# Rows of the expert tiles loaded by SyncE from a row number in a register, where GpSimd gathered them by index

### What is the reference?

```python
logits = xf @ gate_w + gate_b                      # 3125 x 8
probs = softmax(logits)
top2_vals, top2_idx = top_k(probs, 2)
cw = zeros((N, 8)).at[arange(N)[:, None], top2_idx].add(top2_vals)
for w1, bb1, w2, bb2, we in experts:               # w1 256 x 512, w2 512 x 256
    h = gelu(xf @ w1 + bb1)
    acc = acc + we[:, None] * (h @ w2 + bb2)
out = x + acc
```

### What does the change do?

SyncE reads the first row of the tile into a register and loads 128 consecutive rows from there. The waits on the sends move from GpSimd to SyncE, which has two loads of biases (`b1rows`) in the same place of its program; the wait on `s_p2` ahead of tile 0 is 4 * NB - 1 where it was 4 * NB - 2. The limit of six tiles ahead is gone; that of the ring of eight buffers stays. The second pass's loads are no longer tied to GpSimd's step 19.

```diff
@@ sync_program
             e.wait_ge(s_p2, 4 * NB - 1)
             e.dma_start(b1rows[:, 0:early * H], b1_along[0:early * H].partition_broadcast(P)).then_inc(s_b1_rows, 16)
+            e.wait_ge(s_row_ids, 1)
+            for b in range(8):
+                e.wait_ge(s_sent[b], 16 * TOP * len(range(b, FIRST, 8)))
+            for t in range(4):
+                sync_gather(e, t)
             e.wait_ge(s_p2, 4 * NB)
             e.dma_start(b1rows[:, early * H:], b1_along[early * H:].partition_broadcast(P)).then_inc(s_b1_rows, 16)
+            for t in range(4, FTILES):
+                sync_gather(e, t)
+            e.wait_ge(s_row_ids, 2)
+            for b in range(8):
+                e.wait_ge(s_sent[b], 16 * TOP * len(range(b, NT, 8)))
+            for t in range(FTILES, ETILES):
+                sync_gather(e, t)
...
+        def sync_gather(e, t):
+
+            row = e.value_load(row_u[0:1, t:t + 1], min_val=0, max_val=NE * CAP - P)
+            if t >= GOT:
+                e.wait_ge(s_rows_turned, t - GOT + 1)
+                e.wait_ge(s_row_to, t - GOT + 1)
+            e.dma_start(xg_words[:, t % GOT, :], sent_dram[bass.ds(row, P), :]).then_inc(s_rows[t % GOT], 16)
@@ pool_program
-            e.wait_ge(s_row_ids, 1)
-            e.wait_ge(s_p2, 4 * NB - 2)
-            for b in range(8):
-                e.wait_ge(s_sent[b], 16 * TOP * len(range(b, FIRST, 8)))
-            for t in range(AHEAD):
-                pool_gather(e, t)
             for t in range(ETILES):
-                if t < FTILES:
-                    if t + AHEAD < FTILES:
-                        pool_gather(e, t + AHEAD)
-                elif t + AHEAD < ETILES:
-                    pool_gather(e, t + AHEAD)
                 e.wait_ge(s_result_out, t + 1)
                 e.indirect_dma_start(out=picked_dram, ...
                 if t in SENDS_AT:
                     pool_send(e, *SENDS_AT[t])
-                if t == SECOND_AT:
-                    e.wait_ge(s_row_ids, 2)
-                    for b in range(8):
-                        e.wait_ge(s_sent[b], 16 * TOP * len(range(b, NT, 8)))
-                    for k in range(AHEAD):
-                        pool_gather(e, FTILES + k)
-
-        def pool_gather(e, t):
-            if t >= GOT:
-                e.wait_ge(s_rows_turned, t - GOT + 1)
-                e.wait_ge(s_row_to, t - GOT + 1)
-            e.indirect_dma_start(out=xg_words[:, t % GOT, :], out_offset=None, in_=sent_dram,
-                                 in_offset=bass.IndirectOffsetOnAxis(ap=row_u[:, t:t + 1], axis=0)).then_inc(s_rows[t % GOT], 16)
```

More of the change, by code:

```diff
@@ L230, in gnn_moe_kernel @@
         blk_h = blk_f.bitcast(F16)
-        GOT, AHEAD = 8, 6
+        GOT = 8
         SLOT = 13 * 512 // 2
@@ L348, in gnn_moe_kernel @@
         SENDS_AT = {6: (16, 17), 7: (17, 18), 8: (18, 19), 9: (19, 20), 15: (20, 22), 16: (22, 24), 17: (24, 25)}
-        SECOND_AT = 19
         TWICE = 2
-        assert SECOND_AT + AHEAD >= FTILES and SECOND_AT <= FTILES - 4
         COUNT_SCALE = 0.25
```

### What does the profiler show before the change?

The page is one execution under the profiler, slowest core; times in us unless marked ns, Lnnn a source line. Parts: engine busy times, 40 slices in busy tenths (PEclk is TensorE's granted clock), DMA queues, the critical chain, the costliest instruction groups (busy, mean ns, idle before and its releaser), DMA issues. The chain is left out here.

```text
span 1050.5 us, 20759 instructions
## 1 busy us (share of the span) xinstructions
PE 956.8 (91%) x7666; PEld 693.2 (66%) x7666; DVE 624.0 (59%) x1647; ACT 438.0 (42%) x798; POOL 244.1 (23%) x286
## 2 busy tenths in 40 slices
PE   4788999999998999999999999999989998799960
PEld 1667988989897888884444445554567665577740
DVE  8876887878873444653111104456686878466646
ACT  5575787877764001101000001232233654355535
POOL 2200000000000010110000001155455477666620
PEclk9899999999998999999999999899998999999995
DMA  8553555566445687784444634465544133222229
GB/s 272 201 200 146 198 218 218 198 233 239 198 176 192 200 290 246 239 311 172 156 147 142 245 130 143 161 211 182 175 144 154 53 99 103 82 83 84 84 75 334
DMA packets 96188, 187.37 MB, mean 178 GB/s; under 512 B 7118, under 2 KB 71118, under 8 KB 95830
## 3 DMA queue, kind: packets, MB, share of 16 engines
q1 hardware_dynamic: 74294, 126.42, 34.2%
q0 software_dynamic: 18272, 56.14, 16.0%
q10 hardware_dynamic: 3520, 3.42, 1.0%
HBM read 109.07 MB, written 76.88 MB: 177 GB/s over the span
## 5 line engine op out<-in xcount | busy, mean ns | idle before, releaser
L1089 PE MATMUL ps<-region 128*128 128x257 f16 x1250 | 165.2, 273 | 0.0
L1117 PE MATMUL ps<-ef,blocks 125*128 125x257 f16 x1250 | 142.1, 276 | 3.9 <-issue 3.9
L1136 PE MATMUL ps<-blocks,ef 125*128 125x512 f16 (+2 forms) x700 | 142.4, 365 | 1.6 <-DVE ef L1589 1.6
L1117 PEld LDWEIGHTS ps<-ef,blocks 125*128 125x128 f16 x1250 | 123.2, 99 | 22.8 <-issue 4.2
L1052 PE MATMUL ps<-region 128*128 128x512 f16 x625 | 135.9, 379 | 1.1 <-DVE ef L1589 1.1
L1089 PEld LDWEIGHTS ps<-region 128*128 128x128 f16 x1250 | 115.1, 98 | 12.1
L745 ACT ACTIVATE region<-ps 128x500 f16<-128x500 f32 (+1 forms) x175 | 95.6, 547 | 62.8 <-PE ps L1019 59.0
L1136 PEld LDWEIGHTS ps<-blocks,ef 125*128 125x128 f16 x700 | 69.3, 100 | 69.1 <-issue 3.5
L1052 PEld LDWEIGHTS ps<-region 128*128 128x128 f16 x625 | 60.9, 97 | 75.8 <-issue 1.6
L1408 DVE TENSOR_TENSOR blocks<-edge_cols,iota_h 128x1024 f16<-128x1024 f16 (+1 forms) x175 | 110.2, 630 | 0.0
L1019 PE MATMUL ps<-blocks 128*128 128x125 f16 x1250 | 101.0, 220 | 8.5 <-DVE blocks L1408 6.2
(11 more groups left out here) (294 smaller groups left out, 1272.9 us busy)
## 6 DMA issues: line engine op xcount, KB each, us to landing
ounts_src_side_then_rows<-region SPq DMA_DIRECT2D x25, 800.0 KB, 4.7
counts_dst_side<-region SPq DMA_DIRECT2D x25, 800.0 KB, 3.4
region<-ounts_src_side_then_rows SPq DMA_DIRECT2D x25, 800.0 KB, 4.3
blocks<-counts_dst_side SPq DMA_DIRECT2D x10, 1664.0 KB, 10.2
stage<-L_ffn_W POOLq DMA_DIRECT2D x32, 512.0 KB, 5.4
blocks<-counts_dst_side SPq DMA_DIRECT2D x10, 1536.0 KB, 6.5
weights_split<-region POOLq DMA_DIRECT2D x16, 512.0 KB, 5.8
region<-weights_split POOLq DMA_DIRECT2D x16, 512.0 KB, 5.7
```

The lines of the kernel that those rows point to most:

```text
L1089: ins = e.matmul(ps[:, 4 + s % 2, 0:n], counts[:, a, :], feat[:, a, at:at + n], start=a == 0 and at == 0, stop=a == NT - 1 and at == LOW, ...
L1117: ins = e.matmul(ps[:, node_bank(b0 + k), 0:n], block_slot(h)[0:SROWS, s - s0, k * P:(k + 1) * P], ef[0:SROWS, s, at:at + n], start=s == 0 ...
L1136: ins = e.matmul(ps[:, 2 * (n % 2) + fb, 0:w], ef[0:SROWS, s, part * LOW + fb * P:part * LOW + (fb + 1) * P], block_slot(h)[0:SROWS, s - s ...
```

### How long did it take before?

| what | value |
|---|---|
| median of 3 runs | 1051.49 us (1051.47 to 1051.91) |
| profiled execution, its own time | 1052.65 us |
| its span | 1050.5 us |
| granted TensorE clock, mean | 0.963 |
| PE busy | 956.8 us (91%) |
| DVE busy | 624.0 us (59%) |
| POOL busy | 244.1 us (23%) |
| q1, hardware queue | 126.42 MB |
| q0, software queue | 56.14 MB |
| spacing of tiles in the second pass, start of L1264 to the next | 3.27 us |
| twelve matmuls of L1284, usual | 1.47 us |
| first gather of the expert tiles on GpSimd | at 798.08 us |

### What did the forecast say?

TensorE sets the time, but where the change acts it waits for GpSimd's queue. From 1051.5 us, minus 7.1 (waits 5.85, slow matmuls 1.3), plus 0.5 for tile 25 and 0.8 at the start: 1045.7 us, range 1042.5 to 1050.

### Did it help?

New time over old: 0.995, so faster.

The changed kernel takes 1046.64 us (median of 11 runs, 1044.36 to 1048.06), the kernel before 1051.49 us (11 runs, 1048.83 to 1053.16). The ratio is 0.995, with a 95% interval of 0.9939 to 0.9961: faster by 4.85 us. The forecast was 1045.7 us, in a range of 1042.5 to 1050.

The account below looks back on a forecast made before the run.

Parts of the forecast that it names:

- What bounds the kernel at the seam: Where the change acts, TensorE waits for GpSimd's serial queue: tile 24's gather, issued at 898.50 us, comes behind the last send.
- The term for the waits: Second pass: TensorE's waits of 4.40 us and, for the gather before, 1.45 us both go, 5.85 us gained.
- The slow matmuls behind the wait: After the idle time, twelve matmuls at 904.17 us take 2.76 us where 1.47 is usual; 1.3 us gained.
- The last send leaves 2.6 us earlier: On GpSimd, the last row send had two gathers ahead of it and leaves about 2.6 us earlier without them.
- The wait left for tile 25: Tile 25 still needs the last send; its rows come near 900 us, when TensorE asks; 0.5 us of wait allowed.
- The start: SyncE's first loads stand behind the large bias load; tile 0's rows about 1.5 us later, of which 0.8 us counts.
- The strongest way to slower: Tile 0's rows land about 4.5 us late behind the bias load, second-pass waits stay; about 1054 us, slower given 0.11.
- The tail: The end of the kernel, like the scatter, is untouched by the change; no term in the sum.

### Why was the prediction right in its sum, and in which steps it was wrong?

The main cause of the measured 4.85 us: at the seam of the two passes of expert tiles TensorE was held by two gates side by side, both hung on GpSimd's last send of rows, and the change opened both. GpSimd, which had no pause but 0.3 us between two instructions over some 19 us ahead of that send, reached it 3.0 us earlier once the gathers were out of its queue (896.63 us before, 893.60 us after). Gate one was tile 24's gather, issued right behind that send and landing late, after 4.64 us where 2.8 us is the median. Gate two was the landing of the send itself: tile 25 cannot be loaded before it.

Opening the first gate alone gained nothing. With tile 24's gather issued earlier, on GpSimd, the kernel took 1.0008 of the time before, and TensorE waited 5.14 us for tile 25 in place of 4.40 us for tile 24. With SyncE's loads and 19 gathers left on GpSimd into a buffer that nothing reads, so that only the send stayed late, it took 1.0002, with a wait of 4.34 us for tile 25. The kind of transfer alone gained nothing either: with all loads on SyncE, the send early, and tile 24's load put behind the landing of the send, it took 1.001, with a wait of 3.69 us for tile 24. With six tiles loaded by SyncE and fifty still gathered by GpSimd both gates opened, and it took 0.9951, as with all 56 moved (0.995, and 0.9964 in a second set).

Not run was an early last send with tile 24's gather still right behind it. An estimate from the traces: issued at 895.46 us, where GpSimd's next instruction behind the send stands in the kernel after, and landing after 4.64 us as before, the rows would be there at 900.1 us; TensorE asked for them at 898.5 us, which makes a wait of about 1.6 us in place of 4.40 us. So the two gates may be less separate than their names: the time of the send may carry most of both. That stays open.

Point by point:

- **What bounds the kernel at the seam: right in kind, incomplete.** The prediction held that TensorE waits there for GpSimd's queue and not for its own work, and named the gather behind the last send. It counted the 4.40 us wait as removable by taking the gathers away. The second gate was in its text only as an allowance for tile 25, and not as something that alone would take the whole gain back.
- **The term for the waits, 5.85 us = 4.40 + 1.45: mis-sized.** The 4.40 us went. The 1.45 us wait for tile 23 went as well and gave nothing: from tile 0's W1 matmuls (L1264) to tile 23's it took 87.48 us before and 87.44 us after. In its place the trace has 0.64 us of waiting for VectorE and 0.82 us of "issue". What those 0.82 us are was not settled.
- **The slow matmuls behind the wait, 1.3 us: a little more, 1.6 us.** From the turning of tile 24's rows to its W1 matmuls TensorE took 3.55 us before (903.18 to 906.73 us) and 1.98 us after (898.52 to 900.50 us).
- **The last send leaves 2.6 us earlier: right, 3.0 us** (896.63 us before, 893.60 us after). The prediction then reckoned on from 894.5 us, though 896.63 less 2.6 is 894.0 us.
- **The wait left for tile 25, 0.5 us: right only because two misses cancelled.** The send was to land after 2.5 us and landed after 6.01 us; it carries the last 53 nodes, and the two sends of these land after 4.9 and 6.0 us where those of 128 rows take 2.4 to 2.5 us (median). But TensorE asked for tile 25 not near 900 us but near 902 us, since tile 23's wait gave nothing back. The wait was 0.60 us, in a second trace 1.35 us.
- **The start, 0.8 us: mis-sized a little, 1.0 us.** The stretch up to tile 0's W1 matmuls went from 5.85 to 6.87 us. With the first four loads ahead of the bias load it was 5.85 us again. The timed runs do not show it: 0.9959 with that order lies between the 0.995 and 0.9964 of the kernel with all loads moved.
- **The strongest way to slower, tile 0's rows 4.5 us late behind the whole bias load:** the order was as feared, its cost 1.0 us.
- **The tail, put at nothing:** from tile 25's W1 matmuls to the end it took 140.4 us before and 139.9 us after. Over eight traces this stretch runs from 139.3 to 140.4 us, so the 0.5 us may be scatter.

The sum of the prediction was 5.8 us gained, the traces have 4.9 us from the first of the matmuls that rank the nodes' picks (L1216) to the end (246.5 and 241.6 us), the times 4.85 us. It came that near in part by luck: 1.4 us too much for tile 23's wait stood against 0.3 us too little for the slow matmuls and 0.5 us of tail.

### What carries over to other kernels?

When a wait ends on one item of a busy queue, look for the next item that the same queue holds back, and ask what time it would give if the first were free. Here the second gate alone gave the time of both: from the first pick matmul (L1216) to tile 25's W1 matmuls (L1264) it took 106.12 us before and 106.08 us with the first gate open. Moving an instruction forward in a queue that does not idle only moves the lateness; taking instructions out of it is what frees time. Six of 56 gathers gave 2.8 us at the seam, where all of them gave 5.4 us and cost 1.0 us at the start. The Trainium skill says in "DMA: Bandwidth & Descriptors", section "Issuing engines are not separate DMA queues", that issuing from several engines saves only the time it takes to initiate the transfers; the runs agree that this time was the gain here, though only where the order of the loads let it through: at 1.0 us and a gap of 0.3 us for each gather, in a queue without a pause over its last 19 us, it was on the path.

### What did the runs show of the hardware that was not expected?

The send of 53 rows was slower than one of 128, both to issue (1.56 us on GpSimd, where a whole tile takes 0.97 us) and to land (4.9 and 6.0 us, where the median of a whole tile is 2.4 to 2.5 us; 4.9 to 5.0 us and 6.0 to 6.2 us in all the traces). What GpSimd issued right behind it landed late too: tile 24's gather before after 4.64 us, where 2.8 us is the median. Why was not measured.

TensorE's granted clock fell to 1.2 GHz after it had stood still at the seam. Busy time and granted clock of PE by stretches, in the kernel before (window, length, PE busy and instructions, clock as a share of 2.4 GHz, DMA share, GB/s):

```profile
898.00:903.00 5.00, 0.78 (x4) 1.00 0.36 100
903.00:904.00 1.00, 0.82 (x8) 0.76 0.02 4
904.00:905.00 1.00, 1.00 (x6) 0.50 0.00 0
905.00:906.00 1.00, 1.00 (x7) 0.50 0.48 135
906.00:907.00 1.00, 1.00 (x6) 0.54 0.40 85
907.00:908.00 1.00, 1.00 (x6) 1.00 0.42 101
```

The clock is full while the engine stands still and at half from about 903.5 to 906.9 us, while it works again. So a long wait at the seam cost more than its length: behind the waits of 5.14, 4.40, 4.34, 3.69 and 2.15 us twelve W2 matmuls took 2.4 to 2.8 us. Behind those of 0.60, 1.35 and 1.45 us they took 1.47 us.
